# Finer steps for the choice of experts, single scatters, and an earlier start of the last out projection

### What is the reference?

```python
# attention of layer 0: 16 heads of 64, keys are 512 context rows and the 256 latent rows
q = (ln @ Wq).reshape(b, m, h, d).transpose(0, 2, 1, 3)
kv = jnp.concatenate([xn @ Wkv, ln @ Wkv], axis=1)
qn = rmsnorm(q, qn_g) * scale
kn = rmsnorm(k, kn_g)
sim = jnp.einsum('bhid,bhjd->bhij', qn, kn)
attn = jax.nn.softmax(sim.astype(jnp.float32), axis=-1).astype(sim.dtype)
out = jnp.einsum('bhij,bhjd->bhid', attn, v)
out = out.transpose(0, 2, 1, 3).reshape(b, m, h * d)
return out @ Wout + bout
# choice of experts of layer 0: 4 of 8 groups, then 4 of 32 experts, capacity 160 tokens each
xn = _l2norm(xf)
group_scores = xn @ _l2norm(group_centroids).T
_, top_group_idx = jax.lax.top_k(group_scores, n_top_groups)
expert_scores = xn @ _l2norm(expert_centroids).T + bias
masked = expert_scores * group_mask + (1.0 - group_mask) * -1000000000.0
top_scores, top_idx = jax.lax.top_k(masked, K)
gates = jax.nn.softmax(top_scores, axis=-1)
pos = jnp.cumsum(onehot, axis=0)[jnp.arange(N * K), flat_e] - 1
keep = pos < capacity
buf = jnp.zeros((E + 1, capacity, d), xf.dtype).at[e_s, p_s].set(xf[tok])[:E]
```

### Which lines change?

- The batch's tail steps start at a pair's own number (`tail_step` gives 0 to 7 for a pair of a batch), with the out projection in step 1.
- On VectorE the part of the tail from comparing groups to the slots' addresses, 9 pieces in three pairs before, is cut into 16 pieces in four pairs (steps 4 to 7), most of them put between other instructions of the pair.
- Scatters are issued one at a time, at places of their own among GpSimd's additions and norms; formerly in twos. Those of the last two batches come after the loop.
- The out projection runs its 8 pairs in the outer loop and its two row tiles in the inner one, into two banks. For the last batch it begins with the seven pairs that are done, ahead of the first two `kv1`, and waits for the eighth.
- For the last pair, VectorE takes two of the four additions that GpSimd did.
- The transposes, the scores and the counts of the tail (`turn_h`, `route`, `count_back`) move to the end of a pair on TensorE.

```diff
@@ -295,9 +295,9 @@
 
         def tail_step(n):
 
-            if n <= HP or n > HP * NB - 1:
+            if n < HP or n >= HP * NB:
                 return None, None
-            return (n - HP - 1) // HP, (n - HP - 1) % HP
+            return n // HP - 1, n % HP
...
@@ -476,6 +476,8 @@
 
             def add(n, c):
 
+                if n == NP - 1 and c > 2:
+                    return
...
@@ -510,55 +512,65 @@
 
             def scatter(b, i):
 
-                t = QT * b + i // 2
+                t, k = QT * b + i // K0, i % K0
                 pool.wait_ge(dest_ready, 2 * (b + 1))
-                for k in range(2 * (i % 2), 2 * (i % 2) + 2):
-                    g.indirect_dma_start(
...
+                g.indirect_dma_start(
+                    out=slots_in[:, :],
+                    out_offset=bass.IndirectOffsetOnAxis(ap=dest_in[:, t, k:k + 1], axis=0),
+                    in_=h_tok[:, t, :], in_offset=None,
+                    bounds_check=NE * CAP - 1, oob_is_err=False).then_inc(scattered, 16)
 
             for n in range(NP + 1):
-                tb, ts = tail_step(n - 1)
+                tb, ts = tail_step(n)
+                if ts == 4:
...
+                    roots(tb)
                 if n > 0:
                     add(n - 1, 2)
+                if ts == 2:
+                    ln_pow(0, tb)
+                if n > 0:
                     add(n - 1, 3)
-                if ts == 0:
-                    ln_pow(0, tb)
                 if n < NP - 1:
                     norm(n + 1, 0)
                 if n > 0:
                     add(n - 1, 4)
+                if tb and ts == 1:
+                    scatter(tb - 1, 1)
                 if n < NP - 1:
                     norm(n + 1, 1)
+                if ts == 2:
+                    squares(tb)
+                if tb and ts == 2:
+                    scatter(tb - 1, 3)
+                elif tb and ts == 3:
+                    scatter(tb - 1, 5)
+                elif tb and ts == 5:
+                    scatter(tb - 1, 7)
                 if n < NP:
                     add(n, 1)
-                tb, ts = tail_step(n)
-                if ts == 1:
-                    squares(tb)
-                elif ts == 2:
-                    roots(tb)
-                elif ts == 6:
-                    scatter(tb, 0)
-                elif ts == 7:
-                    scatter(tb, 1)
-                elif tb and ts == 0:
+                if tb and ts == 0:
+                    scatter(tb - 1, 0)
+                elif tb and ts == 1:
                     scatter(tb - 1, 2)
-                elif tb and ts == 3:
-                    scatter(tb - 1, 3)
+                elif tb and ts == 2:
+                    scatter(tb - 1, 4)
+                elif tb and ts == 4:
+                    scatter(tb - 1, 6)
                 if n == 0:
                     pool.wait_ge(ld_bc, 64)
...
-            for i in range(1, 4):
+            for i in range(5):
                 scatter(NB - 2, i)
             ln_pow(0, NB - 1)
+            scatter(NB - 2, 5)
             squares(NB - 1)
             roots(NB - 1)
-            for i in range(4):
+            scatter(NB - 2, 6)
+            scatter(NB - 2, 7)
+            for i in range(QT * K0):
                 scatter(NB - 1, i)
...
@@ -761,9 +773,13 @@
 
             def project_o(b):
 
-                for qt in range(QT):
-                    for c in range(HP):
-                        last = t.matmul(PS[:, X_BANK, qt * D:(qt + 1) * D], oT[:, b * HP + c, qt * P:(qt + 1) * P],
+                if b == NB - 1:
+                    pe.wait_ge(o_done, HP * NB - 1)
+                for c in range(HP):
+                    if b == NB - 1 and c == HP - 1:
+                        pe.wait_ge(o_done, HP * NB)
+                    for qt in range(QT):
+                        last = t.matmul(PS[:, X_BANK + qt, 0:D], oT[:, b * HP + c, qt * P:(qt + 1) * P],
                                         w_out[:, c, :], start=(c == 0), stop=(c == HP - 1))
                 last.then_inc(op_filled, QT)
...
@@ -798,27 +814,21 @@
             pe.wait_ge(ld_w0, 64)
             for n in range(NP):
                 after = n < NP - 1
+                tb, ts = tail_step(n)
                 if n > 0:
                     sums(n - 1)
+                if ts == 1:
+                    project_o(tb)
                 if after:
                     turn(n + 1, 1)
-                tb, ts = tail_step(n)
-                if ts == 0:
-                    project_o(tb)
-                elif ts == 1:
-                    turn_h(0, tb, X_BANK, 0)
+                scores(n, 1)
+                if ts == 1:
+                    pe.wait_ge(x_read, 3 * tb + 1)
                 elif ts == 2:
-                    route(tb)
-                elif ts == 5:
-                    count_back(tb)
-                scores(n, 1)
-                if ts == 0:
-                    pe.wait_ge(x_read, 3 * tb + 1)
-                elif ts == 1:
                     pe.wait_ge(ln_evac[0], tb + 1)
-                elif ts == 2:
+                elif ts == 3:
                     pe.wait_ge(x_read, 3 * tb + 2)
-                elif ts == 5:
+                elif ts == 6:
                     pe.wait_ge(x_read, 3 * tb + 3)
                 if after:
                     maxima(n + 1, 0)
@@ -842,10 +852,15 @@
                 weigh(n, 2)
                 if after:
                     scores(n + 1, 0)
+                if ts == 1:
+                    turn_h(0, tb, X_BANK, 0)
+                elif ts == 5:
+                    count_back(tb)
                 if n < NP - 2:
                     turn(n + 2, 0)
+                if ts == 2:
+                    route(tb)
             sums(NP - 1)
-
...
             pe.wait_ge(ld_k1, 48)
             pe.wait_ge(ld_bc, 64)
+            project_o(NB - 1)
             kv1(0)
             kv1(1)
-            pe.wait_ge(o_done, NP)
-            project_o(NB - 1)
             kv1(2)
             turn_h(0, NB - 1, X_BANK, 0)
...
@@ -1208,11 +1222,11 @@
             for n in range(NP):
                 after = n < NP - 1
                 keep_rows(n)
+                tb, ts = tail_step(n)
+                if ts == 6:
+                    weigh_choices(tb)
                 exps(n, 0)
                 exps(n, 1)
-                tb, ts = tail_step(n)
-                if ts == 4:
-                    weigh_choices(tb)
...
@@ -1443,9 +1457,12 @@
             def add(n, c):
 
                 dve.wait_ge(exp_done, 6 * n + c + 1)
-                dve.wait_ge(pool_added, 4 * n + 4)
-                v_.tensor_tensor(p_sum[n % 2][:, :, :], p_sum[n % 2][:, :, :], pT[c][:, :, :], ALU.add) \
-                    .then_inc(dve_added, 1)
+                dve.wait_ge(pool_added, 4 * n + (4 if n < NP - 1 else 2))
+                ins = v_.tensor_tensor(p_sum[n % 2][:, :, :], p_sum[n % 2][:, :, :], pT[c][:, :, :], ALU.add)
+                if c == 5:
+                    ins.then_inc(dve_added, 1)
+                else:
+                    link(ins)
...
                 v_.tensor_tensor(x_tok[:, tiles, :], x_tok[:, tiles, :],
-                                 PS[:, X_BANK, 0:QT * D].rearrange("p (t d) -> p t d", t=QT), ALU.add) \
-                    .then_inc(x_read, 1)
+                                 PS[:, X_BANK:X_BANK + QT, 0:D], ALU.add).then_inc(x_read, 1)
...
+
+            def break_ties(b):
                 link(v_.tensor_tensor(cmp2[:, :, :, :], cmp2[:, :, :, :],
...
+                link(v_.tensor_tensor(cmp1[:, :, :, :], cmp1[:, :, :, :], cmp2[:, :, :, :], ALU.add))
...
                 tiles = slice(QT * b, QT * (b + 1))
-                link(v_.tensor_tensor(cmp1[:, :, :, :], cmp1[:, :, :, :], cmp2[:, :, :, :], ALU.add))
                 link(v_.tensor_reduce(gmask[:, tiles, :], cmp1[:, :, :, :], AX.X, ALU.add))
                 link(v_.tensor_scalar(gmask[:, tiles, :], gmask[:, tiles, :], float(NG // 2), None, ALU.is_lt))
+
+            def add_bias(b):
+                tiles = slice(QT * b, QT * (b + 1))
                 v_.tensor_scalar(gneg[:, tiles, :], gmask[:, tiles, :], 1e9, -1e9, ALU.mult, ALU.add)
...
-            def choose(b):
+            def mask_experts(b):
...
                                       .broadcast_to([P, QT, NG, EG]), ALU.add))
+
+            def choose(b):
...
             def name_choices(b):
-                tiles = slice(QT * b, QT * (b + 1))
...
+                link(last)
...
+            def take_choices(b):
+                tiles = slice(QT * b, QT * (b + 1))
...
             def mark_choices(b):
...
+
+            def count_choices(b):
...
+
+            def bound_places(b):
...
 
             for n in range(NP):
                 after = n < NP - 1
                 tb, ts = tail_step(n)
+                if ts == 5:
+                    name_choices(tb)
+                elif ts == 7:
+                    bound_places(tb)
                 row_maxima(n, 3)
                 negate_maxima(n)
-                if ts == 1:
```

(78 more changed lines are left out.)

### What did one profiled run look like?

The page is one execution under the profiler, slowest core; times in us unless marked ns, Lnnn a source line. Parts: engine busy times, 40 slices in busy tenths (PEclk is TensorE's granted clock), DMA queues, the critical chain, the costliest instruction groups (busy, mean ns, idle before and its releaser), DMA issues.

```text
span 798.6 us, 13613 instructions
## 1 busy us (share of the span) xinstructions
PE 686.8 (86%) x4911; PEld 489.4 (61%) x4911; DVE 476.7 (60%) x939; ACT 340.4 (43%) x696; POOL 405.5 (51%) x389
## 2 busy tenths in 40 slices
PE   2759999999989999899999897889993366899997
PEld 1636767676756676566667564559993155555554
DVE  5746777767777676868667874523332354445544
ACT  1345766655655646446556463223330122222221
POOL 6448677667756977666877655370003761000000
PEclk9869999999999999999999899799997578699999
DMA  9430000000000000000000000536743110001110
GB/s 274 128 106 2 1 1 1 2 1 2 2 1 1 14 8 1 8 1 7 6 4 1 5 2 3 164 94 189 218 122 80 47 40 1 0 21 38 32 30 26
DMA packets 55767, 33.61 MB, mean 42 GB/s; under 512 B 13825, under 2 KB 54264, under 8 KB 55578
## 3 DMA queue, kind: packets, MB, share of 16 engines
q1 hardware_dynamic: 51722, 28.53, 12.6%
q0 software_dynamic: 2048, 3.28, 1.5%
q10 hardware_dynamic: 1936, 0.99, 0.5%
HBM read 25.83 MB, written 7.86 MB: 42 GB/s over the span
## 4 chain that ended last, share of the span: by engine, by line
PE 62%; DVE 16%; POOL 12%; issue 6%; DMA 2%; ACT 1%; POOLq 0%; ACTq 0%; SPq 0%; DVEq 0%
PE PS L725 7%; PE PS L712 7%; PE PS L647 5%; PE PS L660 5%; PE PS L927 4%; PE PS L1030 4%; DVE part_max L1426 4%; PE PS L1017 3%; PE PS L681 3%; PE PS L1020 3%; POOL rk L475 3%; PE PS L670 3%; PE PS L937 3%; POOL oT L577 3%; POOL p_sum L487 3%
## 5 line engine op out<-in xcount | busy, mean ns | idle before, releaser
L1426 DVE TENSOR_REDUCE part_max<-PS 128x2 f32<-128x768 f32 x128 | 122.5, 957 | 61.8 <-PE PS L681 60.9
L487 POOL TENSOR_TENSOR p_sum<-p_sum,pT_all 128x512 f32<-128x512 f32 x96 | 122.0, 1271 | 43.5 <-ACT pT_all L1185 39.4
L1185 ACT ACTIVATE pT_all<-PS,mask_bias 128x512 f32<-128x512 f32 x128 | 85.0, 689 | 71.1 <-PE PS L712 71.0
L475 POOL TENSOR_TENSOR rk<-ssm,neg_half 128x8 f32<-128x8 f32 x64 | 109.0, 1703 | 5.3
L712 PE MATMUL PS<-qT,kT 64*128 64x256 f32 x768 | 101.3, 384 | 0.0
L725 PE MATMUL PS<-pT_all,v_cur 128*64 128x256 f32 x768 | 98.5, 399 | 0.0
L712 PEld LDWEIGHTS PS<-qT,kT 64*128 64x128 f32 x768 | 75.6, 192 | 9.5
L577 POOL DMA_INDIRECT oT<-slots_out,dest_out x32 | 33.0, 1031 | 77.8 <-DMA slots_out<-actT 68.7
L647 PE MATMUL PS<-w_qkv,actT 128*128 128x128 f32 x512 | 69.2, 281 | 1.8 <-DVE actT L1399 1.8
L725 PEld LDWEIGHTS PS<-pT_all,v_cur 128*64 128x64 f32 x768 | 51.7, 142 | 26.8 <-issue 9.5
L1418 DVE TENSOR_TENSOR kn<-PS,rk 128x512 f32<-128x512 f32 x64 | 43.9, 686 | 38.9 <-POOL rk L475 38.9
(11 more groups left out here) (233 smaller groups left out, 1220.8 us busy)
## 6 DMA issues: line engine op xcount, KB each, us to landing
slots_in<-zero_row SPq DMA_DIRECT2D x1, 2560.0 KB, 10.8
w_qkv<-slots_in SPq DMA_DIRECT2D x32, 80.0 KB, 2.2
slots_out<-actT SPq DMA_DIRECT2D x32, 80.0 KB, 2.0
w_g<-in_L_ffn_wg SPq DMA_DIRECT2D x16, 128.0 KB, 2.5
w_u<-in_L_ffn_wu SPq DMA_DIRECT2D x16, 128.0 KB, 2.6
oT<-in_L_ffn_wg SPq DMA_DIRECT2D x16, 128.0 KB, 2.5
oT<-in_L_ffn_wu SPq DMA_DIRECT2D x16, 128.0 KB, 2.5
ctxT<-in_L_ffn_wd SPq DMA_DIRECT2D x16, 128.0 KB, 2.9
```

What stands on the lines that cost most here:

```text
L475: g.tensor_tensor(rk[:, part], ssm[:, part], neg_half[:, 0:8], ALU.pow).then_inc(rk_done, 1)
L487: g.tensor_tensor(p_sum[n % 2][:, :, :], first[:, :, :], pT[c][:, :, :], ALU.add) \
L1185: s_.activation(pT[c][:, :, :], src, ACT.Exp, bias=mask_bias[:, tile_c:tile_c + 1]) \
L1426: v_.tensor_reduce(part_max[:, i // 2, i % 2, :], PS[:, M_BANK:M_BANK + 2, 0:NKEY // 2], AX.X, ALU.max) \
```

### What were the times without the change?

| | before |
|---|---|
| median of 3 runs | 801.52 us |
| lowest, highest | 799.03, 803.84 us |
| the profiled execution | 800.73 us |
| its span in the profile | 798.6 us |
| busy, share of the span | TensorE 86%, VectorE 60%, GpSimd 51%, ScalarE 43% |
| mean granted TensorE clock | 0.933 of full speed |
| end of the attention loop | near 500 us of the span |

### What did the forecast say?

TensorE was taken to bound the loop wherever no choice of experts runs beside it; beside one it also waits for VectorE and GpSimd. 801.5 - 12.5 (loop) - 3.5 (loop's end) = 785.5 us, range 777 to 796.

### Faster or slower?

The kernel now needs 4.2% less time.

The changed kernel takes 767.98 us (median of 4 runs, 765.82 to 768.91) against 801.88 us: 0.9576 of the time before (95% interval 0.954 to 0.9613), 33.9 us less. The profiled execution took 765.82 us with a span of 763.7 us, against 800.73 and 798.6.

The account below looks back on a forecast made before the run.

Parts of the forecast that it names:

- two terms: Gains forecast for the loop beside the batches' tails, 12.5 us, and for the loop's end, net 3.5 us.
- half of the wait back: Pairs beside a batch's tail: of 8 to 9 us TensorE waits, 4, 4.5 and 4 us come back, together 12.5.
- new matmuls: Pairs beside a tail: the choice's own matmuls, mostly the out projection (3.84 us), are about 5 us and stay.
- The loop's end: Last sums and out projection after the loop: some 2 and 3 us go, 1 to 2 come back, net 3.5.
- moving two additions to VectorE: Loop's end: two of GpSimd's three last additions (4.11 us) go to VectorE, some 2 us less.
- the earlier out projection: Loop's end: seven of eight blocks projected during the wait for the last sums, some 3 us less.
- the two projections of layer 1: Loop's end: two projections of the next layer, formerly in the wait, take 1 to 2 us back.
- The way to the other side: Scatters ahead of norms delay TensorE 1.27 us each, 20 us against 16 gained, so 805.5 us; slower 0.04.

### Why was the prediction wrong in size?

The forecast was 785.5 us, faster by 16, and the kernel came out 33.9 us faster, at 768.0. The direction and the places were right; two terms were put at half of what they came to.

**The main cause.** The attention loop goes over 32 pairs of heads, and beside eight of them runs the tail of the batch before (its out projection, layer norm, choice of experts and scatters). TensorE fills the row maxima of the next pair of heads in four parts, and can fill a part only when VectorE has read an earlier one. VectorE's pieces of the group choice stood between these reads. With the pieces of the group choice and the naming alone moved out of there, the kernel before went from 801.8 to 785.6 us, 16.2 us less, about half of the whole gain, and the three pairs concerned (one in each tail) from 17.44, 19.04 and 19.04 us to 12.68 each. That these pairs were the place was said beforehand.

**The step that failed first: "half of the wait back".** The prediction saw 8 to 9 us of waiting in the eight pairs beside a batch's tail and took 4 to 4.5 of it as gain, 12.5 in all, since six steps of the choice stay in one pair and VectorE has as much to do there as before. The loop gained 27.8 us in its three tails: 8.5, 9.7 and 9.7, the whole wait and not half of it. VectorE was not short of time in that pair. It works 12.48 of 12.90 us there now, and TensorE waits for it for 0.3 us. It was the order that cost: between the reciprocal of the softmax sums and the third read of the maxima VectorE had 9.7 us of unbroken work, now 5.2. What moved went ahead of the reciprocal, in part into time in which VectorE had waited for GpSimd, and behind the third read. An estimate of how much of a wait goes, made from how much work stays in the pair, was the wrong measure; counting what stays between two reads would have been the right one.

**What the prediction left out: the clock.** In the long pairs the granted clock stood at 0.82 to 0.90, and the same matmuls kept TensorE busy for 14.4 to 15.4 us instead of 12.6. With the choice and the naming alone moved, the clock in these pairs was 1.00. With the choice and the naming put back among the reads of the changed kernel, the pairs took 15.85 to 16.04 us, also at 1.00, and the kernel 778.5 us. So of the 17.0 us by which the three pairs are shorter, 9.4 are VectorE's order at the full clock. Some 5.3 are TensorE at its lower level behind the third read (a granted clock of 0.50 to 0.54), 1.6 in batch 0 and 1.8 in each of the others: one group of matmuls took 3.51 to 3.68 us for 1.95. The other 2.3 us are two small operations of VectorE in batches 1 and 2 that were long while GpSimd added; this division is read from two traces. The prediction's rows held the sign: TensorE's busy time rose by 6.6 and 7.8 us beside the tails, and only about 5 of that was taken for new matmuls (the changed kernel has 4.3 and 4.4), without asking what the rest was.

The Trainium skill ("TensorE: Matmul & The Clock Gate", What's actually happening) has the clock at one of two levels, set by how busy the engine has been. The trace agrees with the two levels: eight matmuls of layer 1's value projection at the loop's end took 2.08 us where the granted clock was near 0.5 and 1.16 at full speed. The runs here do not show when the clock falls: waits much alike, 3.6 and 3.4 us in a pair, left it at 0.82 in one kernel and at 1.00 in another.

**The loop's end: 3.5 forecast, 7.06 by the profiles.** The sum was 2 us from moving two additions to VectorE, 3 from the earlier out projection, 1 to 2 back for the two projections of layer 1 that it displaced. With the last out projection put back behind the key projections, the kernel took 772.0 us, 4.1 more; with the last pair's additions back on GpSimd too, 773.6, 5.6 more. These differences of 4.1 and 1.5 us look like the forecast terms, but they are in good part something else. The residual add behind the out projection starts 4.46 us sooner in the changed kernel: 2.4 by the projection's place, near the forecast, 0.4 by the additions and not 2, and 1.7 by a term that the prediction did not have, the two scatters that GpSimd issued ahead of its last additions and now issues behind them. No run put those scatters back; the 1.7 us are what the two edits leave, and with both undone GpSimd's last addition still ended 1.8 us sooner than in the kernel before, counted from the last row shifts. The other 2.6 us lie between the residual add and the first expert: with the projection late, TensorE ran at its lower level (0.53) there for 11 us after idle time. The way from the residual add to the first expert took 32.1 to 33.7 us in the four profiles of kernels with the late projection and 29.5 to 31.4 in the four with the early one. So where the additions seemed to come out at their forecast 2 us, that was luck, and the clock was left out here too.

**The other pairs.** 10.8 us of the loop's gain are in pairs that the prediction gave no term of their own. The pair of the layer norm went from 14.3 to 12.9 us, 4.2 in the three tails. In the kernel before, TensorE's transposes there waited for the scaled keys, because the layer norm stood ahead of the sums of squares on VectorE (timeline of TensorE):

```profile
299.45 0.66 PE L670 MATMUL PS<-ident,kn 128*128 128x128 f32 x4 [0.46 <-DVE kn L1418]
...
301.42 0.66 PE L670 MATMUL PS<-ident,kn 128*128 128x128 f32 x4 [0.74 <-DVE kn L1418]
```

In the changed kernel it comes behind them, and TensorE has no wait in that pair. These 1.2 us of the 1.4 are read from the trace; none of the runs moved the layer norm by itself, nor the tail's matmuls on TensorE. Of the other 6.6 us, 4.9 are in the two pairs behind the choice of each batch, which took 13.1 to 13.8 us each and now take 11.9 to 12.9. Moving the choice and the naming alone left them at 13.2 to 13.8, so this is another part of the change. With the scatters in twos again, two of them took 0.6 us more; where the rest comes from is not shown.

**The way to the other side that did not come.** Single scatters ahead of the norms were to pass 1.27 us each to TensorE. Only one of a batch's eight stands directly ahead of a norm, in the pair of the out projection, and that pair takes 16.30 us in batch 0, which has no scatters beside it, and 16.30 in batches 1 and 2. The pair with the layer norm takes 12.90 in all three, with two scatters in the latter. With the scatters put back into twos the loop was 1.1 us longer, not shorter. GpSimd had the room.

**What stays open.** How firmly the clock holds at the loop's end: the changed kernel's profile has it at 1.00 there, and three kernels with the very same loop's end, changed only in the loop, had 0.93 to 0.96 and took 45.76 to 46.32 us for it instead of 44.40, so 1 to 2 us of the 7.06 come and go. Why the clock fell in the long pairs of the kernel before and not in much the same pairs with the choice and the naming put back; one small addition stood on the other side of the first read there, so TensorE's waits were not cut up alike. What the layer norm's new place, the tail's matmuls and the scatters at the loop's end are worth by themselves.

### What carries over to other kernels?

When one engine fills a buffer and another reads it several times in a row, look at what stands between those reads in the reader's own order, not at how busy the reader is: here the same work cost nothing where the reader had a gap, most of it ahead of the first read, and up to 6 us a pair in an unbroken row between the reads, the lower clock included. Read a wait's price with the clock beside it: where busy time grows though the instructions are the same, the engine has run at its lower level as well, and taking the wait away can give back more than its own length. When an edit undone gives the time that was forecast for it, look in the trace whether the work that it was to move has moved by that much. At a loop's end, give the engine that waits for the last piece the work on the pieces that are done.

### What did the runs show of the hardware?

VectorE's small operations stretched while GpSimd added. In the kernel before, an addition of 128x128 took 1.80 us and a comparison of 128x16 took 0.93 us, where the same lines took 0.29 and 0.18 us at the loop's end; GpSimd was at two additions of the softmax sums in that time:

```profile
331.76 2.69 POOL L487 TENSOR_TENSOR p_sum<-p_sum,pT_all 128x512 f32<-128x512 f32 x2
```

The comparison ends at 334.48 us, GpSimd's second addition at 334.45. A read of the maxima, which comes from PSUM, kept its 0.96 us beside a later addition of that pair (339.89 and 339.64 us). In the changed kernel one operation of that pair is still stretched, 1.08 us for 0.23. The Trainium skill ("SBUF — State Buffer", Who interferes with whom) says that VectorE and GpSimd share a pair of ports under an exclusive lock, and that a VectorE operation with two inputs in SBUF contends with a GpSimd instruction that reads SBUF; in some forms with one input, whichever engine issues first keeps the pair for its whole instruction. The trace agrees: 1.51 and 0.75 us were lost in one pair, both while GpSimd added. No run took GpSimd's additions away to show it by itself.
